# A two-bank maximum and a DMA for the row of maxima in an eight-core attention block

## The chip, the cores and the metric

The kernel runs on the 8 cores of one Trainium2 chip, one image of the batch on each core, with the same program and no traffic between the cores. The metric is the device time of the slowest core in microseconds (us). Before the change it is 529.84 us, the median of 3 runs (529.75 to 531.32).

## The reference, cut to what matters

```python
x = x + conv(_gn(x))                       # group norm, then one attention block, then the residual
qkv = einsum('bnc,cd->bnd', x, qkv_w) + qkv_b          # B=8, N=1024, C=768, 12 heads of 64
q, k = rope(q), rope(k)
attn = softmax(einsum('bhqd,bhkd->bhqk', q * SCALE, k))
out = einsum('bhqk,bhkd->bhqd', attn, v)
y = einsum('bhwc,cd->bhwd', out, proj_w) + proj_b
```

The softmax needs a maximum for each query, which is subtracted ahead of the exponential. All matmuls are done in fp32 accuracy by splitting operands in a high and a low part.

## The kernel before, in words

The 12 heads are worked in 6 **pairs** (p = 0 to 5). A pair has two heads of two query halves of 512 each, so 4 **units** (the row for one unit is 512 queries long), and each unit has 8 key tiles of 128 keys. That makes 32 **steps** in a pair (i = 0 to 31). In step i TensorE does, in this order: `scores` of step i+2 (two matmuls into one of three `st` banks), the **y jobs** of step i, some of the products and transposes that make the next pair's q, k and v (the x plan, in the bank `bx`), and `values` of step i (two matmuls into `u1` and `u2`). ScalarE takes two exponentials from each `st` bank (`exps`), VectorE subtracts one from the other (`p_low`), and GpSimd adds up the exponentials (`add_up`). A matmul of `scores` for step n waits for `p_low` of step n-3.

The **y jobs** share the two PSUM banks of `by` and are of three kinds.

- `max`: scores of 128 queries against 512 keys; VectorE's `maximum` (line 825) reduces the bank to one column of `maxes`. A unit has 8 of them (4 query tiles by 2 key halves), and after the eighth, line 832 folds the pairs of columns to `neg_m`.
- `row`: four matmuls (line 1107) with `neg_m` broadcast as weights turn those 512 numbers, which lie down the partitions, into a row. ScalarE's `minus_max_row` (line 649) copies the row into partition 64 of the query tile `qb`, where the second matmul of `scores` (line 1059) subtracts the maximum from every score: `kb` holds ones in that partition. The first key tile of a unit waits for that copy.
- `sum`: two matmuls with ones (lines 1111 and 1112) add up the softmax denominators of an earlier unit; ScalarE copies one row (line 661) out of the bank.

The jobs stand in one list, `Y_ORDER`, and alternate strictly between the two banks: job n waits until job n-2 has been read (`y_free[bank]`). `Y_PLAN` says by hand which step has which jobs. Each engine works its own instructions strictly in order, so a wait holds up everything behind it on that engine. On VectorE the order in a step is: `unit_sum`, `v_lo` (line 818, which waits for ScalarE's `v_hi`, line 643, which waits for the transposes of v), the maxima of the step, `p_low` of step i+2, then weights and rotary work. On ScalarE it is: `exps` of step i+2, the row's copy, `v_hi`, the sum's copy, and then evacuations, rounding and the split of weights (`split_w`, line 591). All DMAs are issued by SyncE (SP).

Of the kernel before, what the change touches and what calls it, by code (L numbers as in the profile page):

```python
# [126 lines left out]


def y_jobs_at(pair, i):
# [11 lines left out]
    return sorted(named, key=lambda j: j[0] == "row")  # L141
# [30 lines left out]
POOL_SETUP, DVE_SETUP = 6, 6  # L172


def build(nc, xT, wqkv, bqkv, ropeT, wp, bp, out):
# [12 lines left out]
    with ExitStack() as ctx:  # L188
# [87 lines left out]
        last_sum_bank = y_bank(("sum", LAST_UNIT))[0]  # L276
# [19 lines left out]
        y_done, y_free = [sem("y_done0"), sem("y_done1")], [sem("y_free0"), sem("y_free1")]  # L296
# [9 lines left out]
        negm_done = sem("negm_done")  # L306
# [27 lines left out]
        def _(sp):  # L334
# [142 lines left out]
        def _(pool):  # L477
# [33 lines left out]
            def add_up(p, i):  # L511
# [18 lines left out]
                if r == 3:  # L530
                    pool.wait_ge(acc_done, unit * 3 + 3)
                    if unit:

                        bank, n_before = y_bank(("sum", unit - 1))
                        pool.wait_ge(y_done[bank], n_before + 1)
# [51 lines left out]
        def _(act):  # L587
# [132 lines left out]
            minus_max_row(("row", 0, 0, 0))  # L720
# [4 lines left out]
            for p in range(PAIRS):  # L725
                e, nxt, made, turned_v = p + 1, p < LAST, evacuations(p), transposes(p)
                splits = SPLIT_W if p else FIRST_SPLIT_W
                for i in range(TILES):
# [6 lines left out]
                    for j in jobs:  # L735
                        if j[0] == "row":
# [511 lines left out]
```

## Time and profile before

| what | value |
|---|---|
| median of 3 runs | 529.84 us (529.75 to 531.32) |
| the profiled execution | 531.23 us |
| its span on the slowest core (core 3) | 529.5 us (cores: 525.3 to 529.5) |
| mean granted TensorE clock | 0.984 to 0.990 on the eight cores |
| busy PE, DVE, ACT, POOL | 477.8, 420.1, 348.7, 360.4 us |
| one pair in the middle (p = 3) | 277.9 to 347.6 us, 69.7 us long |

TensorE's busy time counts matmuls that overlap: one that shows 0.39 us starts 0.23 us after the one ahead of it. The first five pairs follow one another from about 65 to 415 us with nearly the same pattern, so a stretch read in one of them stands for the others. The last pair has output products in place of the next pair's projections.

### The profile page before, as it was taken

To read this page: it belongs to the slowest core of one execution; us is meant where nothing else is said; L and a number is where in the kernel's file an instruction comes from. 1 tells how busy PE (TensorE), PEld (TensorE's weight loads), DVE (VectorE), ACT (ScalarE), POOL (GpSimd) and SP (SyncE) were. 2 spreads that over 40 slices of the span, in tenths; PEclk is the share of its full clock that TensorE was granted. 3 is DMA by queue.
4 is the path that set the end of the run, shared out by engine and by line. 5 is a ranking of instruction groups with operands and counts; after the bars stand their busy time and mean duration, and the time that the engine had idled before them with its cause. 6 is when DMAs were issued, how large, how long until landed. Compare 5 with 4: busy or idle time off the path is not lost.

```text
span 529.5 us, 7023 instructions; the slowest of 8 cores (525.3 to 529.5 us)
## 1 busy us (share of the span) xinstructions
PE 477.8 (90%) x2086; PEld 371.6 (70%) x2086; DVE 420.1 (79%) x625; ACT 348.7 (66%) x606; POOL 360.4 (68%) x271
## 2 busy tenths in 40 slices
PE   0399999989999999999899999999999728999997
PEld 0288578666887777887778877788777416877785
DVE  5666579988788988779888898878898798575665
ACT  0442368878778687877788697777877928454630
POOL 5100039997769998698998599986989964535620
PEclk9999999999999999999999999999999958999999
DMA  8626721330622335214324235062145632200006
GB/s 208 199 59 141 177 71 30 81 81 21 151 70 71 87 74 121 79 40 121 71 61 110 71 89 121 21 150 70 42 107 172 132 127 107 72 4 1 20 12 238
DMA packets 24229, 48.72 MB, mean 92 GB/s; under 512 B 9344, under 2 KB 9344, under 8 KB 24192
## 3 DMA queue, kind: packets, MB, share of 16 engines
q1 hardware_dynamic: 24192, 48.28, 35.3%
q8 instruction: 17, 0.28, 0.2%
q14 instruction: 20, 0.16, 0.1%
HBM read 19.80 MB, written 3.19 MB: 43 GB/s over the span
## 4 chain that ended last, share of the span: by engine, by line
PE 66%; DVE 12%; issue 9%; ACT 8%; DMA 3%; POOL 1%; SPq 1%; ACTq 0%; DVEq 0%; POOLq 0%
PE bx L996 16%; PE by L1101 7%; PE bx L1014 7%; PE u L1077 6%; PE st L1058 6%; PE st L1059 6%; PE u L1071 6%; PE st L996 4%; DVE maxes L825 3%; DMA att<-xT 2%; ACT st L612 2%; DVE p_lo L804 2%; DVE raw_k L810 2%; PE by L1107 2%; PE st L1014 2%
## 5 line engine op out<-in xcount | busy, mean ns | idle before, releaser
L611 ACT ACTIVATE p_hi<-st 128x512 fp32r<-128x512 f32 x192 | 114.9, 598 | 86.7 <-PE st L1059 84.5
L804 DVE TENSOR_TENSOR p_lo<-st,p_hi 128x512 fp32r<-128x512 f32 x192 | 130.7, 683 | 22.6 <-ACT st L612 21.8
L528 POOL TENSOR_TENSOR acc<-acc,p_hi 128x512 f32<-128x512 f32 x92 | 126.5, 1396 | 27.8 <-ACT p_hi L611 23.1
L825 DVE TENSOR_REDUCE maxes<-by 128x1 f32<-128x512 f32 x192 | 124.7, 683 | 25.3 <-PE by L1101 25.2
L612 ACT ACTIVATE st<-st 128x512 f32<-128x512 f32 x192 | 114.5, 596 | 0.0
L523 POOL TENSOR_TENSOR acc<-p_hi 128x512 f32<-128x512 f32 x46 | 62.9, 1386 | 49.3 <-ACT p_hi L611 49.3
L1077 PE MATMUL u<-p_lo,vs 128*128 128x512 f32 x192 | 77.9, 406 | 5.2 <-DVE p_lo L804 3.7
L1071 PE MATMUL u<-p_hi,vs 128*128 128x512 f32 x192 | 77.7, 405 | 1.5 <-issue 1.5
L1058 PE MATMUL st<-qa,ka 128*128 128x512 f32 x192 | 76.2, 397 | 2.6 <-ACT qb L649 2.6
L1101 PE MATMUL by<-ka,qa 128*128 128x512 f32 x184 | 65.2, 408 | 13.6 <-DVE maxes L825 13.1
L1059 PE MATMUL st<-qb,kb 128*128 128x512 f32 x192 | 75.7, 394 | 0.0
L996 PE MATMUL bx<-xn_hi,w_hi 128*128 128x512 f32 x174 | 68.5, 394 | 0.2 <-DVE w_lo L793 0.2
L996 PE MATMUL bx<-xn_lo,w_hi 128*128 128x512 f32 x174 | 68.3, 392 | 0.0
L996 PE MATMUL bx<-xn_hi,w_lo 128*128 128x512 f32 x174 | 68.2, 392 | 0.0
L1101 PEld LDWEIGHTS by<-ka,qa 128*128 128x128 f32 x184 | 35.0, 190 | 28.5 <-DVE maxes L825 20.8
L1077 PEld LDWEIGHTS u<-p_lo,vs 128*128 128x128 f32 x192 | 36.7, 191 | 18.4 <-DVE p_lo L804 7.6
L541 POOL TENSOR_TENSOR sum_lo<-acc_sum,sum_hi 128x512 fp32r<-128x512 f32 x23 | 31.1, 1351 | 22.1 <-ACT sum_hi L677 21.8
L1058 PEld LDWEIGHTS st<-qa,ka 128*128 128x128 f32 x192 | 36.4, 190 | 11.8 <-issue 4.7
L1071 PEld LDWEIGHTS u<-p_hi,vs 128*128 128x128 f32 x192 | 36.6, 191 | 9.6 <-issue 3.2
L1059 PEld LDWEIGHTS st<-qb,kb 128*128 128x128 f32 x192 | 36.4, 189 | 8.0
L996 PEld LDWEIGHTS bx<-xn_hi,w_hi 128*128 128x128 f32 x174 | 32.7, 188 | 8.6 <-ACT raw_k L625 0.7
L996 PEld LDWEIGHTS bx<-xn_hi,w_lo 128*128 128x128 f32 x174 | 32.7, 188 | 7.1
(211 smaller groups left out, 802.8 us busy)
## 6 DMA issues: line engine op xcount, KB each, us to landing
w_raw<-wqkv SPq DMA_DIRECT2D x16, 384.0 KB, 3.7
ka<-k_hi SPq DMA_DIRECT2D x24, 256.0 KB, 4.3
att<-xT SPq DMA_DIRECT2D x6, 512.0 KB, 9.4
rot<-raw_q SPq DMA_DIRECT2D x48, 64.0 KB, 2.0
qa<-q_hi SPq DMA_DIRECT2D x12, 256.0 KB, 3.0
qb<-q_hi SPq DMA_DIRECT2D x12, 256.0 KB, 3.7
qa<-raw_q SPq DMA_DIRECT2D x12, 256.0 KB, 4.3
kb<-raw_k SPq DMA_DIRECT2D x12, 256.0 KB, 4.4
```

Of the source, the lines that this page charges most:

```text
L523: m = g.tensor_tensor(acc[:, j], p_hi[:, j], p_hi[:, 2 + j], ALU.add)
L528: m = g.tensor_tensor(acc[:, j], acc[:, j], p_hi[:, 2 * r + j], ALU.add)
L611: a.activation(p_hi[:, k], st[:, n % ST], ACT.Exp, scale=SCALE).then_inc(hi_done, 1)
L612: a.activation(st[:, n % ST], st[:, n % ST], ACT.Exp, scale=SCALE).then_inc(exp_done, 1)
L804: v.tensor_tensor(p_lo[:, n % (KT // 2)], st[:, n % ST], p_hi[:, i % KT], ALU.subtract).then_inc(lo_done, 1)
L825: v.tensor_reduce(maxes[:, i // 2, i % 2:i % 2 + 1], by[:, bank], AX.X, ALU.max, negate=True).then_inc(y_free[bank], 1)
L996: return t_.matmul(bank, wt[:, t * P:t * P + P], xt[:, t * N + half * Q:t * N + half * Q + Q], start=i == 0, stop=i == PROD - 1)
L1058: t_.matmul(st[:, n % ST], ka[h][:, key], qa[h][:, qs], start=True, stop=False)
L1059: t_.matmul(st[:, n % ST], kb[h][:, key], qb[h][:, qs], start=False, stop=True).then_inc(st_done, 1)
L1071: t_.matmul(u1[:], vs[h][:, k, 0:2 * D], p_hi[:, k], start=k == 0, stop=k == KT - 1)
L1077: t_.matmul(u2[:], vs[h][:, k, D:3 * D], p_lo[:, n % (KT // 2)], start=k == 0, stop=k == KT - 1).then_inc(pv_done, 1)
L1101: m = t_.matmul(by[:, bank], queries[:, qt * P:qt * P + P], keys[:, kh * Q:kh * Q + Q], start=True, stop=True)
```

## The change

A `max` job becomes two matmuls, one into each bank, with the same 128 queries against both key halves. One reduction over 1024 elements writes its column of `neg_m` directly: 4 jobs in a unit instead of 8, and the folding reduction goes. The 128 queries of a job are every fourth one of the half (`half * Q + i : ... : 4`), so that partition p holds four neighbouring queries and the 128 by 4 numbers of `neg_m` are the row of 512 in order. The `row` job goes with its four matmuls and ScalarE's copy. In its place ScalarE issues a DMA of 2 KB from `neg_m` to partition 64 of `qb`, in the step that `ROWS` names (4, 12, 20 and 28; the row of the next pair's first unit was in step 29 before). Since a job takes both banks, every y job now waits for all earlier maxima (`y_free`) and all earlier sums (`sum_free`). Only the second matmul of a unit's first `scores` waits for the row (`row_load`), and the first maximum of a unit waits on VectorE until the last row has left `neg_m`.

```diff
+ROWS = {4: (0, 0, 1), 12: (0, 1, 0), 20: (0, 1, 1), 28: (1, 0, 0)}
...
-    0: [mx(0, 1, 0), mx(0, 1, 1)], 1: [mx(0, 1, 2), mx(0, 1, 3)], 2: [mx(0, 1, 4), mx(0, 1, 5)],
-    3: [mx(0, 1, 6), mx(0, 1, 7)], 4: [row(0, 1)], 5: [mx(1, 0, 0)], 6: [("sum", -1)], 7: [mx(1, 0, 1)],
-    8: [mx(1, 0, 2)], 9: [mx(1, 0, 3), mx(1, 0, 4)], 10: [mx(1, 0, 5)], 11: [mx(1, 0, 6), mx(1, 0, 7)],
-    12: [row(1, 0)], 13: [("sum", 0), mx(1, 1, 0)], 14: [mx(1, 1, 1)], 15: [mx(1, 1, 2), mx(1, 1, 3)],
-    17: [mx(1, 1, 4), mx(1, 1, 5)], 19: [mx(1, 1, 6), mx(1, 1, 7)], 20: [row(1, 1)], 23: [("sum", 1)],
-    25: [mx(0, 0, 0, 1), mx(0, 0, 1, 1)], 26: [mx(0, 0, 2, 1), mx(0, 0, 3, 1)],
-    27: [mx(0, 0, 4, 1), mx(0, 0, 5, 1)], 28: [mx(0, 0, 6, 1), mx(0, 0, 7, 1)], 29: [("sum", 2), row(0, 0, 1)],
+    0: [mx(0, 1, 0)], 1: [mx(0, 1, 1)], 2: [mx(0, 1, 2)], 3: [mx(0, 1, 3)],
+    5: [mx(1, 0, 0)], 6: [("sum", -1)], 7: [mx(1, 0, 1)], 9: [mx(1, 0, 2)], 11: [mx(1, 0, 3)],
+    13: [("sum", 0)], 14: [mx(1, 1, 0)], 15: [mx(1, 1, 1)], 17: [mx(1, 1, 2)], 19: [mx(1, 1, 3)],
+    23: [("sum", 1)], 25: [mx(0, 0, 0, 1)], 26: [mx(0, 0, 1, 1)], 27: [mx(0, 0, 2, 1)], 28: [mx(0, 0, 3, 1)],
+    29: [("sum", 2)],
...
-            def minus_max_row(job):
...
-                a.copy(qb[h][D:D + 1, half * Q:half * Q + Q], by[D:D + 1, bank]).then_inc(y_free[bank], 1)
+            def minus_max_row(e, h, half):
+                act.wait_ge(y_free, OTHERS_BEFORE["max", e, h, half, 3] + 1)
+                a.dma_start(qb[h][D:D + 1, half * Q:half * Q + Q].bitcast(fp32), neg_m[:].bitcast(fp32)).then_inc(row_load, 16)
...
-                v.tensor_reduce(maxes[:, i // 2, i % 2:i % 2 + 1], by[:, bank], AX.X, ALU.max,
-                                negate=True).then_inc(y_free[bank], 1)
-                if i == 7:
...
-                    v.tensor_reduce(neg_m[:], maxes[:], AX.X, ALU.min).then_inc(negm_done, 1)
+                dve.wait_ge(y_done, Y_AT[job] + 1)
+                unit = job[1] * UNITS + 2 * job[2] + job[3]
+                if i == 0 and unit:
+
+                    dve.wait_ge(row_load, unit * 16)
+                v.tensor_reduce(neg_m[:, i:i + 1], by[:].rearrange("p a q -> p (a q)"), AX.X, ALU.max,
+                                negate=True).then_inc(y_free, 1)
...
                 t_.matmul(st[:, n % ST], ka[h][:, key], qa[h][:, qs], start=True, stop=False)
+                if k == 0:
+
+                    pe.wait_ge(row_load, (p * UNITS + u) * 16 + 16)
...
-                bank, n_before = y_bank(j)
-                if n_before:
-                    pe.wait_ge(y_free[bank], n_before)
+                if OTHERS_BEFORE[j]:
+                    pe.wait_ge(y_free, OTHERS_BEFORE[j])
+                if SUMS_BEFORE[j]:
+                    pe.wait_ge(sum_free, SUMS_BEFORE[j])
...
-                    qt, kh = half * 4 + i // 2, i % 2
-                    m = t_.matmul(by[:, bank], queries[:, qt * P:qt * P + P], keys[:, kh * Q:kh * Q + Q],
-                                  start=True, stop=True)
-                elif j[0] == "row":
-                    _, e, h, half = j
-                    pe.wait_ge(negm_done, e * UNITS + 2 * h + half + 1)
-                    for i in range(4):
-                        m = t_.matmul(by[:, bank, i * P:i * P + P], neg_m[:, i:i + 1].to_broadcast([P, P]),
-                                      ident_r[:], start=True, stop=True)
+                    for kh in range(HALVES):
+                        m = t_.matmul(by[:, kh], queries[:, half * Q + i:half * Q + Q:4], keys[:, kh * Q:kh * Q + Q],
+                                      start=True, stop=True)
```

The order of the instructions moves at three places that the prediction speaks of. First, TensorE in steps 4 to 6 of pair 3: the transposes of v (`bx<-ident,raw_v`), the row, the first maximum of the next unit (`by<-ka,qa`) and the sum (`by<-sum_hi,ones`); `u` is `values`, `st` is `scores`. Before:

```order
L1041 MATMUL bx<-ident,raw_v 128x64 x7
L1107 MATMUL by<-ident_r,neg_m 128x128 [waits negm_done,y_free0]
L1107 MATMUL by<-ident_r,neg_m 128x128 x3
L1071 MATMUL u<-p_hi,vs 128x512 [waits hi_done]
L1077 MATMUL u<-p_lo,vs 128x512 [waits lo_done]
L1058 MATMUL st<-qa,ka 128x512 [waits lo_done]
L1059 MATMUL st<-qb,kb 128x512
L1101 MATMUL by<-ka,qa 128x512 [waits set1_k_load,set1_q_load,y_free1]
L1071 MATMUL u<-p_hi,vs 128x512 [waits hi_done]
L1077 MATMUL u<-p_lo,vs 128x512 [waits lo_done]
L1058 MATMUL st<-qa,ka 128x512 [waits y_free0,kb0_load,lo_done,set0_k_load,set0_q_load]
L1059 MATMUL st<-qb,kb 128x512
L1111 MATMUL by<-sum_hi,ones 128x512 [waits sumlo_done,y_free0]
```

With the change:

```order
L1029 MATMUL bx<-ident,raw_v 128x64 x7
L1060 MATMUL u<-p_hi,vs 128x512 [waits hi_done]
L1066 MATMUL u<-p_lo,vs 128x512 [waits lo_done]
L1044 MATMUL st<-qa,ka 128x512 [waits lo_done]
L1048 MATMUL st<-qb,kb 128x512
L1091 MATMUL by<-ka,qa 128x512 [waits set1_q_load,set1_k_load,sum_free,y_free]
L1091 MATMUL by<-ka,qa 128x512
L1060 MATMUL u<-p_hi,vs 128x512 [waits hi_done]
L1066 MATMUL u<-p_lo,vs 128x512 [waits lo_done]
L1044 MATMUL st<-qa,ka 128x512 [waits kb0_load,lo_done,set0_k_load,set0_q_load]
L1048 MATMUL st<-qb,kb 128x512 [waits row_load]
L1095 MATMUL by<-sum_hi,ones 128x512 [waits sumlo_done,sum_free,y_free]
```

The four row matmuls are gone, and the sum, which waited for the row's bank to be read, now waits for the maximum that was issued four matmuls earlier.

Second, VectorE in steps 3 to 5 of the same pair: `maxes<-by` or `neg_m<-by` is a maximum, `p_lo` is `p_low`, `vs<-bx,vs` is `v_lo`. Before:

```order
L825 TENSOR_REDUCE maxes<-by 128x1 [waits y_done0]
L825 TENSOR_REDUCE maxes<-by 128x1 [waits y_done1]
L832 TENSOR_REDUCE neg_m<-maxes 128x4 [waits y_free0,y_free1]
L804 TENSOR_TENSOR p_lo<-st,p_hi 128x512 [waits pv_done,exp_done]
L818 TENSOR_TENSOR vs<-bx,vs 128x8x64 [waits vhi_done]
L804 TENSOR_TENSOR p_lo<-st,p_hi 128x512 [waits pv_done,exp_done]
L825 TENSOR_REDUCE maxes<-by 128x1 [waits y_done1]
```

With the change:

```order
L823 TENSOR_REDUCE neg_m<-by 128x1 [waits y_done]
L799 TENSOR_TENSOR p_lo<-st,p_hi 128x512 [waits pv_done,exp_done]
L813 TENSOR_TENSOR vs<-bx,vs 128x8x64 [waits vhi_done]
L799 TENSOR_TENSOR p_lo<-st,p_hi 128x512 [waits pv_done,exp_done]
L823 TENSOR_REDUCE neg_m<-by 128x1 [waits row_load,y_done]
```

The maximum of step 5 keeps its place behind `v_lo` and a `p_low`, and waits for the row's DMA too.

Third, ScalarE in steps 28 to 30 of pair 3: the split of weights (`w_hi<-w_raw`), the row, `v_hi` (`vs<-bx`). Before:

```order
L611 ACTIVATE p_hi<-st 128x512 [waits acc_done,pv_done,st_done]
L612 ACTIVATE st<-st 128x512
L591 ACTIVATE w_hi<-w_raw,rstd 128x768 [waits x_done,w_load]
L611 ACTIVATE p_hi<-st 128x512 [waits acc_done,pv_done,st_done]
L612 ACTIVATE st<-st 128x512
L649 CAST qb<-by 1x512 [waits y_done1]
L643 CAST vs<-bx 128x8x64 [waits pv_done,x_done]
```

With the change:

```order
L611 ACTIVATE p_hi<-st 128x512 [waits acc_done,pv_done,st_done]
L612 ACTIVATE st<-st 128x512
L647 DMA qb<-neg_m 1x128x4 [waits y_free]
L591 ACTIVATE w_hi<-w_raw,rstd 128x768 [waits x_done,w_load]
L611 ACTIVATE p_hi<-st 128x512 [waits acc_done,pv_done,st_done]
L612 ACTIVATE st<-st 128x512
L643 CAST vs<-bx 128x8x64 [waits pv_done,x_done]
```

The row's DMA stands one step earlier than the copy did, ahead of the split of weights, and waits for the maximum of the same step.

## Rows read from the trace of the kernel before

**Rows 1.** The page: the span, and each engine's busy time with share and instructions.

```profile
span 529.5 us, 7023 instructions; the slowest of 8 cores (525.3 to 529.5 us)
PE 477.8 (90%) x2086; PEld 371.6 (70%) x2086; DVE 420.1 (79%) x625; ACT 348.7 (66%) x606; POOL 360.4 (68%) x271
```

**Rows 2.** The page: the chain of waits that ended last, by engine and by line.

```profile
PE 66%; DVE 12%; issue 9%; ACT 8%; DMA 3%; POOL 1%; SPq 1%; ACTq 0%; DVEq 0%; POOLq 0%
PE bx L996 16%; PE by L1101 7%; PE bx L1014 7%; PE u L1077 6%; PE st L1058 6%; PE st L1059 6%; PE u L1071 6%; PE st L996 4%; DVE maxes L825 3%; DMA att<-xT 2%; ACT st L612 2%; DVE p_lo L804 2%; DVE raw_k L810 2%; PE by L1107 2%; PE st L1014 2%
```

**Rows 3.** Timeline of pair 3, steps 2 to 6: start, length, instruction [idle before <-releaser].

```profile
280.39 0.63 PE L1101 MATMUL by<-ka,qa 128*128 128x512 f32 x2
282.23 0.62 PE L1101 MATMUL by<-ka,qa 128*128 128x512 f32 x2
...
284.67 0.60 PE L1041 MATMUL bx<-ident,raw_v 64*128 64x64 f32 x7
284.98 0.59 ACT L612 ACTIVATE st<-st 128x512 f32<-128x512 f32 x1
285.20 0.66 PE L1107 MATMUL by<-ident_r,neg_m 128*128 128x128 f32 x4
285.70 0.44 PE L1071 MATMUL u<-p_hi,vs 128*128 128x512 f32 x1
285.90 0.58 ACT L649 CAST qb<-by 1x512 fp32r<-1x512 f32 x1 [0.32 <-PE by L1107]
286.68 0.39 PE L1101 MATMUL by<-ka,qa 128*128 128x512 f32 x1
...
287.12 0.69 DVE L818 TENSOR_TENSOR vs<-bx,vs 128x512 fp32r<-128x512 f32 x1 [2.37 <-ACT vs L643]
287.82 0.39 PE L1111 MATMUL by<-sum_hi,ones 128*128 128x512 f32 x1
288.33 0.68 DVE L825 TENSOR_REDUCE maxes<-by 128x1 f32<-128x512 f32 x1
```

**Rows 4.** Groups of instructions by line: busy us, mean ns of one, idle before it.

```profile
L825 DVE TENSOR_REDUCE maxes<-by 128x1 f32<-128x512 f32 x192 | 124.7, 683 | 25.3 <-PE by L1101 25.2
L832 DVE TENSOR_REDUCE neg_m<-maxes 128x4 fp32r<-128x8 f32 x24 | 3.9, 162 | 0.8
L1101 PEld LDWEIGHTS by<-ka,qa 128*128 128x128 f32 x184 | 35.0, 190 | 28.5 <-DVE maxes L825 20.8
```

**Rows 5.** Timeline before the first pair: a subtraction over 1024 elements on VectorE.

```profile
58.52 1.22 DVE L814 TENSOR_TENSOR raw_k<-raw_k,k_hi 128x1024 fp32r<-128x1024 f32 x1
```

**Rows 6.** The smallest transfers: size and us to landing; then SP's issue, ns min/median/max.

```profile
cols<-t SPq DMA_DIRECT2D x46, 2.0 KB, 1.7
reciprocals<-cols_inv SPq DMA_DIRECT2D x11, 4.0 KB, 1.4
...
L376 SPq DMA_DIRECT2D cols<-t x46: 463/546/1414, 97.4 to 502.7; - x46
```

**Rows 7.** Timeline of pair 3, steps 28 to 32.

```profile
337.85 0.60 ACT L612 ACTIVATE st<-st 128x512 f32<-128x512 f32 x1
338.02 1.28 DVE L825 TENSOR_REDUCE maxes<-by 128x1 f32<-128x512 f32 x2
338.37 0.92 ACT L591 ACTIVATE w_hi<-w_raw,rstd 128x768 fp32r<-128x768 f32 x1
340.92 0.58 ACT L649 CAST qb<-by 1x512 fp32r<-1x512 f32 x1 [0.66 <-PE by L1107]
341.75 0.47 PE L1058 MATMUL st<-qa,ka 128*128 128x512 f32 x1 [0.35 <-ACT qb L649]
342.73 0.60 ACT L611 ACTIVATE p_hi<-st 128x512 fp32r<-128x512 f32 x1
```

**Rows 8.** Timeline of the last pair, step 1: one VectorE and one GpSimd instruction.

```profile
422.05 10.56 DVE L856 TENSOR_TENSOR w_hi<-att,xn_hi 128x512 fp32r<-128x512 f32 x1
429.58 2.48 POOL L528 TENSOR_TENSOR acc<-acc,p_hi 128x512 f32<-128x512 f32 x2
```

More of the change, by code:

```diff
@@ L139, in y_jobs_at @@
         named.append(("sum", LAST_UNIT - 1))
-    return sorted(named, key=lambda j: j[0] == "row")
-Y_ORDER = [("max", 0, 0, 0, i) for i in range(8)] + [("row", 0, 0, 0)]
+    return named
+Y_ORDER = [("max", 0, 0, 0, i) for i in range(4)]
 for _p in range(PAIRS):
     for _i in range(TILES):
-        if (_p, _i) == (LAST, TILES - KT):
-            Y_ORDER.append(("sum", LAST_UNIT))
         Y_ORDER += y_jobs_at(_p, _i)
 Y_AT = {j: n for n, j in enumerate(Y_ORDER)}
+SUMS_BEFORE = {j: sum(i[0] == "sum" for i in Y_ORDER[:n]) for j, n in Y_AT.items()}
+OTHERS_BEFORE = {j: n - SUMS_BEFORE[j] for j, n in Y_AT.items()}
 X_ORDER = [("tr", 0, 0)]
@@ L368, in sums_to_columns @@
                 sp.wait_ge(lorow_done, unit + 1)
-                bank, n_before = y_bank(("sum", unit))
-                sp.wait_ge(y_free[bank], n_before + 1)
+                sp.wait_ge(sum_free, unit + 1)
                 half = unit % HALVES
@@ L532, in add_up @@
                     if unit:
[L534 to L535 removed]
+                        pool.wait_ge(y_done, Y_AT["sum", unit - 1] + 1)
                     g.tensor_tensor(acc_sum[:], acc[:, 0], acc[:, 1], ALU.add).then_inc(fold_done, 1)
@@ L656, in hi_sum_row @@
             def hi_sum_row(unit):
-                bank, n_before = y_bank(("sum", unit))
-                act.wait_ge(y_done[bank], n_before + 1)
+                act.wait_ge(y_done, Y_AT["sum", unit] + 1)
                 rows_free(unit)
                 r = SUM_ROWS[0]
-                a.copy(t1(unit)[r:r + 1, :], by[r:r + 1, bank]).then_inc(y_free[bank], 1)
+                a.copy(t1(unit)[r:r + 1, :], by[r:r + 1, 0]).then_inc(sum_free, 1)
             def unit_out(unit):
@@ L674, in split_sum @@
                 if unit:
-                    bank, n_before = y_bank(("sum", unit - 1))
-                    act.wait_ge(y_done[bank], n_before + 1)
+                    act.wait_ge(y_done, Y_AT["sum", unit - 1] + 1)
                 a.copy(sum_hi[:], acc_sum[:]).then_inc(sumhi_done, 1)
@@ L719, in _ @@
             act.wait_ge(pad_done, 4)
-            minus_max_row(("row", 0, 0, 0))
+            minus_max_row(0, 0, 0)
             v_hi(0, 0)
@@ L734, in _ @@
                     jobs = y_jobs_at(p, i)
-                    for j in jobs:
-                        if j[0] == "row":
-                            minus_max_row(j)
+                    if row_at(p, i):
+                        minus_max_row(*row_at(p, i))
                     if i in turned_v:
@@ L911, in _ @@
                     qk_lo(0, o)
-            for i in range(8):
-                if i == 4:
+            for i in range(4):
+                if i == 2:
                     qk_lo(0, "k")
@@ L958, in _ @@
             v.tensor_tensor(t1(LAST_UNIT)[0:D, :], u1[0:D, :], t1(LAST_UNIT)[0:D, :], ALU.add).then_inc(t2_done, 1)
-            bank, n_before = y_bank(("sum", LAST_UNIT))
-            dve.wait_ge(y_done[bank], n_before + 1)
+            dve.wait_ge(lastsum_done, 1)
             for n, (part, cut) in enumerate(quarters):
                 dve.wait_ge(lastlow_done, n + 1)
-                v.tensor_tensor(last_low[part, :], by[part, bank, cut], last_low[part, :], ALU.add).then_inc(lastden_done, 1)
+                v.tensor_tensor(last_low[part, :], by[part, last_sum_bank, cut], last_low[part, :], ALU.add).then_inc(lastden_done, 1)
             dve.wait_ge(t2_done, PAIRS * UNITS)
@@ L1050, in scores @@
                     pe.wait_ge(kb_load[h], p * 16 + 16)
-                    bank, n_before = y_bank(("row", p, h, half))
-                    pe.wait_ge(y_free[bank], n_before + 1)
                 if n >= ST:
@@ L1168, in _ @@
                             project(o, e, which, first, first + n)
-                    for j in jobs:
-                        if j[0] == "row":
-                            y_job(j)
                     if i % KT:
```

56 lines of the change are left out of this document (22 added, 34 removed).

## The prediction, made blind

> **What bounds the kernel now.** I read the page's busy times first, then the chain of waits, then the timeline of a pair in the middle. TensorE is busy for 90% of the span [rows 1]; since its matmuls overlap, that alone doesn't say that it is the bound. The chain of waits does: 66% of it is TensorE, 12% VectorE, 8% ScalarE [rows 2]. So time taken from TensorE in a pair comes back nearly whole, unless a wait takes its place. The reader should see in the chain that the row matmuls of line 1107 hold 2% of it, and the maxima on VectorE (line 825) 3%.
>
> The timeline then shows how the engines stand to one another [rows 3]. In steps 4 to 6 of pair 3 TensorE runs without a gap: transposes, row, values, scores, maximum at 286.68, sum at 287.82. VectorE is far behind there. It sits idle for 2.37 us, held at the head of its queue by `v_lo`, which waits for ScalarE's `v_hi`, which stands behind the row's copy. Only at 288.33 does it reduce the bank that TensorE filled at 286.68, half a microsecond after TensorE has issued the sum into the other bank. Two banks made that lag free. This is the place to look at.
>
> **The change part by part.** The profiled execution took 531.23 us, of which 529.5 us are the span [rows 1]; it is 1.4 us above the median of the runs shown. I add the terms to 531.2 and take 1.4 us off at the end.
>
> *The row leaves TensorE.* In rows 3 the four matmuls take from 285.20 to the next start at 285.70, 0.50 us. 24 rows of 0.50 would be 12.0 us; the chain gives line 1107 2% of 529.5 us, 10.6 us [rows 2]. I take the chain's: **-10.6 us**, if nothing else holds TensorE there.
>
> *VectorE's own work.* 192 reductions of 683 ns become 96 over 1024 elements [rows 4]. Two in a row take 1.28 us now [rows 7]; the nearest row for 1024 elements is a subtraction of 1.22 us [rows 5], with 1.37 us (twice 683) as the upper end. So 0.06 us is saved for each, 5.8 us in all, and the 24 folds of 162 ns [rows 4] go, 3.9 us. Only what lies on the path counts: VectorE has 12% of the chain [rows 2], which makes about **-1.0 us** of the 9.7 us.
>
> *The sum of step 6 waits for the maximum of step 5.* Every y job now waits for all maxima before it. ScalarE ends its exponentials at 285.57 (284.98 and 0.59), and needs no row any more: it issues the DMA instead of waiting 0.32 us and copying 0.58 us [rows 3]. An issue by SyncE shows as 0.46 to 1.41 us, 0.55 in the middle [rows 6]; on ScalarE it is between next to nothing and that, say 0.1 to 0.55. From the end of the copy (286.48) to the start of `v_lo` (287.12) it took 0.64 us, and from there to the maximum 1.21 us [rows 3]. So `v_lo` starts at 286.3 to 286.8, the maximum at 287.5 to 288.0, it ends 1.22 us later, and the sum starts at 288.7 to 289.2. Without the row it could have started at 287.32. The wait is 1.4 to 1.9 us, and TensorE has everything else queued behind it. I take 1.7 us, nearer to the upper end because the issue by SyncE is the nearest row. Pairs 1 to 5 have this sum: **+8.5 us**. The row of step 4 is issued at 285.6 and lands in 1.4 to 1.7 us [rows 6], by 287.3, just as the second `scores` matmul wants it; even if it is 0.5 us late, the sum behind it waits longer, so it costs nothing more. Nor does the maximum of step 5, which waits for the same landing and isn't at the head of its queue before 287.5.
>
> *The end of a pair.* In step 28 ScalarE is free at 338.45, and the DMA now stands at the head of its queue until the maximum of the same step is reduced [rows 7]. The two maxima ended at 339.30; the one in their place can't have its matmuls run under the reduction before, so I put its end at 339.5. ScalarE waits 1.05 us, issues for 0.1 to 0.55 us, and starts the split of weights at 339.6 to 340.05 in place of 338.37. From that split to the exponential at 342.73 it took 4.36 us, of which 0.66 was waiting for the row and about 0.60 the copy; 3.1 us remain. So that exponential comes at 342.7 to 343.2, 0 to 0.4 us later, and `p_low` and `values` follow it. The row's own landing, by 341.4, is hidden under `scores`, which started at 341.75. Since TensorE gives 0.5 us of row and 0.35 us of waiting away there, which I have counted as gained, the loss against the sum is 0.5 to 1.2 us in each of five pairs, taken as 0.85: **+4.2 us**.
>
> *Steps 0 to 3.* Maxima of one step and the next follow each other at 1.84 us (280.39 to 282.23) [rows 3]. With one set of banks a turn is 0.63 us of matmuls, 1.22 us of reduction and some 0.1 us of signals, 1.95 us. So each of three steps loses about 0.1 us (0 to 0.2), in six pairs: **+1.8 us**, 0 to 3.6. The turn has more room where products lie between the jobs.
>
> *The first row, ahead of the loop.* A landing of 1.4 to 1.7 us, and an issue, take the place of 0.58 us of copy, with TensorE waiting: **+1.0 us**.
>
> *Queues.* The DMA is ScalarE's first; SyncE, GpSimd and their orders keep their work. The transfer shares the DMA engines with SyncE's 256 KB moves, and its landing could stretch as theirs do. The weights of a maximum are now every fourth column. The weight load takes 190 ns [rows 4], matmuls start 0.23 us apart, and the seven transposes, each with a load of 128 columns, take 0.60 us together [rows 3], so the load itself is far shorter than the matmul that hides it. I cost it at nothing; uncovered, a load twice as long would add 0.15 us to each of 192 matmuls.
>
> The Trainium skill speaks against that edit: SBUF — State Buffer, in the section on the DMA port swizzle, says that an access which moves to a new 16-byte line each time pays a penalty, and four fp32 columns are such a step. By it the sum would be up to 28 us higher; by the rows, where the load has room, unchanged. No trace shows a strided load yet.
>
> Sum: -10.6 - 1.0 + 8.5 + 4.2 + 1.8 + 1.0 = +3.9 us. So 531.2 + 3.9 = 535.1 us by the profiled execution, and **533.7 us** against the median. With the lower ends of the debits (7.0, 2.5, 0, 0.8) the sum is -1.3 us, with the upper ends (9.5, 6.0, 3.6, 1.2) +8.7 us, and late landings could add 1 to 2 us.
>
> **The rivals.**
>
> *The rows pay and the sum's wait falls into slack.* Later in a pair the chain passes through VectorE and ScalarE, which hold a fifth of it [rows 2]; if that stretch ends when it did, what TensorE lost in step 6 is forgiven. Then the 8.5 us fall away: 525.2 us, **faster**. It decides at the point where TensorE's delay of some 1.2 us behind step 6 is less than the slack ahead of VectorE's stretch. Against it: TensorE feeds ScalarE and so VectorE in every step, and their work starts later too.
>
> *The long stall of the last pair goes.* One subtraction on VectorE takes 10.56 us there, where its kind takes 0.7, while GpSimd works without a pause until 432.06 (429.58 and 2.48) [rows 8]. Both operands lie in SBUF. If the change shifts the start so that it meets a gap of GpSimd, 9.9 us go: 523.8 us, **faster**. Against it: with the new turn it starts 0.1 to 0.2 us later relative to GpSimd, which has the same queue of ready work. The Trainium skill has a rule for this (SBUF — State Buffer, Who interferes with whom): a VectorE instruction with two SBUF inputs contends with GpSimd's reads, and a reduction never does. The 10.56 us agree with it; whether the stall moves, no trace here shows yet.
>
> *Nothing measurable.* Debits at the lower ends: -1.3 to +1.6 us, about 530 us.
>
> *The strided weight loads show.* If each takes 0.38 us and the next matmul waits for it: 533.7 + 28, 562 us.
>
> *The change doesn't do what it says*: the row arrives by DMA but ScalarE is held as long as by the copy. That is the upper end of the issue cost, inside the forecast.
>
> **How the numbers follow.** The measurement can tell about 0.3%, 1.6 us, from no change. I give the forecast (slower by 1.6 to 10 us) 0.59, the strided loads 0.05, nothing measurable 0.14, the wait falling into slack 0.12, the stall going 0.10. So slower 0.64, same 0.14, faster 0.22. The forecast's own range is 531.5 to 540 us; for 8 in 10 the range takes in "nothing measurable" and the upper part of the fast cases: 525 to 540 us.
>
> **What would show it.** Right: in the profile after, the sum of line 1095 in step 6 waits 1.4 to 1.9 us for a reduction of line 823; the reduction takes about 1.2 us; ScalarE idles about 1 us ahead of its DMA in step 28; a landing near 1.7 us; weight loads near 190 ns. Wrong: no wait at the sum, pairs shorter than 69.7 us, the 10.56 us gone, or spacing above 0.23 us between the two matmuls of a maximum.

## The result and the profile after

Slower: the ratio of the change to before is **1.0223**, with a 95% interval of 1.0204 to 1.0243, from the executions in the faster of the chip's two states (one of the change, 567.14 us, was in the slower one, with a lower granted clock on one die). The medians are 541.96 us (5 executions) and 530.98 us (5), so +11.0 us, where the forecast was 533.7 us with a range of 525 to 540. The sign was forecast; the size was not, and the largest loss came from a term that the forecast had made small. The profiled execution took 542.80 us, with a span of 541.1 us on core 6.

The page of the changed kernel, its span, busy times and chain by engine and by line, then two groups of instructions (busy us, mean ns of one | idle before it), which answer to [rows 1, 2, 4]:

```profile
span 541.1 us, 6769 instructions; the slowest of 8 cores (536.1 to 541.1 us)
...
PE 482.4 (89%) x1990; PEld 374.6 (69%) x1990; DVE 406.2 (75%) x504; ACT 334.4 (62%) x582; POOL 361.6 (67%) x271
...
PE 63%; DVE 18%; issue 9%; ACT 5%; DMA 3%; SPq 0%; POOL 0%; DVEq 0%; ACTq 0%; POOLq 0%
PE bx L984 15%; PE by L1091 9%; DVE neg_m L823 8%; PE bx L1002 7%; PE u L1066 6%; PE u L1060 5%; PE st L1048 5%; PE st L1044 5%; PE st L984 4%; DVE p_lo L799 4%; DMA att<-xT 2%; DVE raw_k L805 2%; PE st L1002 2%; PE u L984 2%; ACT st L612 1%
...
L823 DVE TENSOR_REDUCE neg_m<-by 128x1 fp32r<-128x1024 f32 x96 | 117.3, 1222 | 47.7 <-PE by L1091 47.6
...
L1091 PEld LDWEIGHTS by<-ka,qa 128*128 128x128 f32 x184 | 50.1, 315 | 25.4 <-DVE neg_m L823 21.7
```

VectorE does 14 us less, ScalarE too, yet VectorE's share of the chain rose from 12% to 18%, and the reductions' from 3% to 8%: TensorE now waits for them, and they for TensorE (47.6 us). The reduction takes the 1.22 us forecast. The weight load of a maximum takes 0.31 us, not 0.19.

Where the time went is read from the timeline: the 192 starts of the first `scores` matmul mark the steps. The table gives means over the eight cores of each profiled execution (mean span 527.1 us before, 538.2 us after), the forecast by its own terms beside them. A pair counts here from its first `scores` matmul, so the first two steps in it are steps 30 and 31 of the pair before.

| stretch | before | after | change | forecast |
|---|---|---|---|---|
| first `scores` to step 1 of pair 0 | 4.87 | 8.10 | +3.2 | +1.0 |
| pairs 1 to 4, each | 70.46 | 73.04 | +2.58 | +0.9 |
| of it steps 1 to 3 | 5.77 | 6.65 | +0.88 | +0.3 |
| steps 5 to 8 (the sum) | 8.99 | 10.34 | +1.35 | +1.7 |
| steps 26 to 28 | 5.09 | 6.06 | +0.97 | 0 |
| steps 30 and 31 (end of the pair) | 2.06 | 2.77 | +0.71 | +0.85 |
| steps 4 and 20 (a row each) | 5.80 | 4.91 | -0.89 | -0.88 |
| steps 12 to 15 (a row, and maxima) | 9.01 | 8.97 | -0.04 | -0.44 |
| step 29 (a row) | 3.39 | 3.04 | -0.35 | -0.44 |
| the other steps | 30.35 | 30.29 | -0.06 | -0.2 |
| last pair, to its last `scores` | 92.25 | 89.64 | -2.6 | +0.5 |

**The turn.** Timeline of pair 3, steps 0 to 2 (start, length, instruction, idle before it), which answers to the first of [rows 3]:

```profile
283.64 0.54 PEld L1091 LDWEIGHTS by<-ka,qa 128*128 128x128 f32 x2
283.87 0.63 PE L1091 MATMUL by<-ka,qa 128*128 128x512 f32 x2
284.33 0.39 PE L984 MATMUL bx<-xn_hi,w_hi 128*128 128x512 f32 x1
...
287.74 0.54 PEld L1091 LDWEIGHTS by<-ka,qa 128*128 128x128 f32 x2 [0.25 <-DVE neg_m L823]
287.75 0.85 PE L1091 MATMUL by<-ka,qa 128*128 128x512 f32 x2
288.63 1.23 DVE L823 TENSOR_REDUCE neg_m<-by 128x1 fp32r<-128x1024 f32 x1 [0.35 <-PE by L1091]
289.92 0.87 PE L1091 MATMUL by<-ka,qa 128*128 128x512 f32 x2
290.82 1.23 DVE L823 TENSOR_REDUCE neg_m<-by 128x1 fp32r<-128x1024 f32 x1 [0.36 <-PE by L1091]
```

From one reduction to the next it takes 2.19 us, where I had 1.95 and before it was 1.84. The parts: 1.23 us of reduction, 0.06 us to TensorE, 0.87 us for two matmuls, 0.03 us back. I had 0.63 us for the matmuls. They take 0.63 us only where nothing is awaited: at 283.87 the load had run beside the matmul ahead, and the next matmul starts 0.46 us later. At 287.75 the load starts with the wait's end, and TensorE has nothing to hide it under.

**The sum of step 6, and the end of the pair.** Timeline of pair 3, steps 4 to 6, then of steps 27 to 31 of pair 2, as [rows 3] and [rows 7]:

```profile
295.12 0.59 ACT L612 ACTIVATE st<-st 128x512 f32<-128x512 f32 x1
295.63 0.59 ACT L643 CAST vs<-bx 128x512 fp32r<-128x512 f32 x1
296.26 0.69 DVE L813 TENSOR_TENSOR vs<-bx,vs 128x512 fp32r<-128x512 f32 x1 [1.44 <-ACT vs L643]
297.46 1.22 DVE L823 TENSOR_REDUCE neg_m<-by 128x1 fp32r<-128x1024 f32 x1
298.73 0.50 PE L1095 MATMUL by<-sum_hi,ones 128*128 128x512 f32 x1 [0.83 <-DVE neg_m L823]
```

```profile
276.65 0.59 ACT L612 ACTIVATE st<-st 128x512 f32<-128x512 f32 x1
277.42 1.23 DVE L823 TENSOR_REDUCE neg_m<-by 128x1 fp32r<-128x1024 f32 x1 [0.36 <-PE by L1091]
278.67 0.48 ACTq L647 DMA_DIRECT2D qb<-neg_m  x1
279.25 0.94 ACT L591 ACTIVATE w_hi<-w_raw,rstd 128x768 fp32r<-128x768 f32 x1 [2.01 <-DVE neg_m L823]
...
283.05 0.50 PE L1066 MATMUL u<-p_lo,vs 128*128 128x512 f32 x1 [0.55 <-DVE p_lo L799]
```

Both waits stand where they were forecast. The sum waits 0.83 us, not 1.4 to 1.9, as the DMA's issue in step 4 costs ScalarE nothing: `v_hi` follows the exponential without a gap. The stretch still loses 1.35 us: 0.23 us of it are the second matmul of step 5's maximum, which the forecast left out there. In step 28 ScalarE is idle for 2.01 us, where the forecast had 1.05 us of waiting and 0.1 to 0.55 us of issue. From the end of the exponential (277.24) it waits 1.43 us for the maximum, which the three slow turns ahead of it (0.34 us each) make late. Then it issues, and the split of weights starts 0.58 us after the issue began.

**The start and the last pair.** Timeline around the first `scores`, with two stretches (PE, PEld, DVE, ACT, POOL busy, granted clock, DMA share, GB/s), and of the last pair:

```profile
63.68 0.53 ACTq L647 DMA_DIRECT2D qb<-neg_m  x1
64.23 0.50 PE L1044 MATMUL st<-qa,ka 128*128 128x512 f32 x1
66.94 0.79 PE L1048 MATMUL st<-qb,kb 128*128 128x512 f32 x1 [2.20 <-DMA qb<-neg_m]
...
64.00:67.00 3.00, 0.80 (x7) 0.37 (x4) 1.61 (x2) 0.77 (x2) 0.00 (x0) 0.84 0.65 147
67.00:70.00 3.00, 3.00 (x7) 2.41 (x8) 0.81 (x2) 2.23 (x5) 0.00 (x0) 0.50 0.70 191
```

```profile
436.67 1.29 POOL L541 TENSOR_TENSOR sum_lo<-acc_sum,sum_hi 128x512 fp32r<-128x512 f32 x1
437.05 1.47 DVE L848 TENSOR_TENSOR w_hi<-att,xn_hi 128x512 fp32r<-128x512 f32 x1
...
447.69 2.82 DVE L848 TENSOR_TENSOR q_hi<-att,xn_lo 128x512 fp32r<-128x512 f32 x2
450.44 1.21 DVE L823 TENSOR_REDUCE neg_m<-by 128x1 fp32r<-128x1024 f32 x1
451.70 0.76 PE L1095 MATMUL by<-sum_hi,ones 128*128 128x512 f32 x1 [4.71 <-DVE neg_m L823]
```

The first row needs 3.26 us from issue to the matmul that wants it (the 24 transfers land in 1.9 us in the middle, 4.0 us at most), TensorE waits 2.20 us of it, and the granted clock is then 0.50, the lower of its two levels (1.2 of 2.4 GHz), for the next stretch. The wait is the same on all eight cores (2.18 to 2.24 us), but the clock falls on five of them only: there the stretch at the start takes 8.5 to 9.7 us, on the other three 7.0, where before it was 4.9. In the last pair the subtraction that took 10.56 us [rows 8] takes 1.47 us; but behind it the sum of step 6 waits 4.71 us for a maximum which stands behind two more subtractions.

### The profile page after: what moved, and what is told of

Its sections match the earlier page's. It is cut to its first block, busy times and chain, and to the rows that moved or that the text cites. A ratio compares the mean times of both kernels' runs of the same rounds, so it can differ in the third digit from the quotient of the medians.

```text
span 541.1 us, 6769 instructions; the slowest of 8 cores (536.1 to 541.1 us)
## 1 busy us (share of the span) xinstructions
PE 482.4 (89%) x1990; PEld 374.6 (69%) x1990; DVE 406.2 (75%) x504; ACT 334.4 (62%) x582; POOL 361.6 (67%) x271
## 4 chain that ended last, share of the span: by engine, by line
PE 63%; DVE 18%; issue 9%; ACT 5%; DMA 3%; SPq 0%; POOL 0%; DVEq 0%; ACTq 0%; POOLq 0%
PE bx L984 15%; PE by L1091 9%; DVE neg_m L823 8%; PE bx L1002 7%; PE u L1066 6%; PE u L1060 5%; PE st L1048 5%; PE st L1044 5%; PE st L984 4%; DVE p_lo L799 4%; DMA att<-xT 2%; DVE raw_k L805 2%; PE st L1002 2%; PE u L984 2%; ACT st L612 1%
## 5 line engine op out<-in xcount | busy, mean ns | idle before, releaser
L823 DVE TENSOR_REDUCE neg_m<-by 128x1 fp32r<-128x1024 f32 x96 | 117.3, 1222 | 47.7 <-PE by L1091 47.6
L1048 PE MATMUL st<-qb,kb 128*128 128x512 f32 x192 | 77.1, 402 | 2.2 <-DMA qb<-neg_m 2.2
L1091 PE MATMUL by<-ka,qa 128*128 128x512 f32 x184 | 68.0, 452 | 8.8 <-DVE neg_m L823 8.7
L1091 PEld LDWEIGHTS by<-ka,qa 128*128 128x128 f32 x184 | 50.1, 315 | 25.4 <-DVE neg_m L823 21.7
L984 PEld LDWEIGHTS bx<-xn_lo,w_hi 128*128 128x128 f32 x174 | 33.1, 190 | 7.0
```

The costliest lines, as they stand in the source:

```text
L823: v.tensor_reduce(neg_m[:, i:i + 1], by[:].rearrange("p a q -> p (a q)"), AX.X, ALU.max, negate=True).then_inc(y_free, 1)
L984: return t_.matmul(bank, wt[:, t * P:t * P + P], xt[:, t * N + half * Q:t * N + half * Q + Q], start=i == 0, stop=i == PROD - 1)
L1048: t_.matmul(st[:, n % ST], kb[h][:, key], qb[h][:, qs], start=False, stop=True).then_inc(st_done, 1)
L1091: m = t_.matmul(by[:, kh], queries[:, half * Q + i:half * Q + Q:4], keys[:, kh * Q:kh * Q + Q], start=True, stop=True)
```

## The experiments

Ratios are to the kernel before, measured on the same chip, with 95% intervals; 0.001 is 0.53 us. The changed kernel itself was measured again, beside the sum in step 8 and the three mendings below:

> The changed kernel itself, on the chip of the two others: 540.5 to 543 us, and the long subtraction of the last pair short on every core.

Ratio 1.0202 (1.0174 to 1.0230), as expected; the subtraction took 1.3 to 1.7 us on the eight cores.

### The two halves of the change

Two-bank maxima alone, the row by four matmuls and a copy as before (part of the edit, against the changed kernel):

```diff
+    if row_at(pair, i):
+        named.append(("row", *row_at(pair, i)))
...
-                a.dma_start(qb[h][D:D + 1, half * Q:half * Q + Q].bitcast(fp32), neg_m[:].bitcast(fp32)).then_inc(row_load, 16)
+                a.copy(qb[h][D:D + 1, half * Q:half * Q + Q], by[D:D + 1, 1]).then_inc(row_free, 1)
...
-                        m = t_.matmul(by[:, kh], queries[:, half * Q + i:half * Q + Q:4], keys[:, kh * Q:kh * Q + Q],
+                        m = t_.matmul(by[:, kh], queries[:, half * Q + i * P:half * Q + i * P + P], keys[:, kh * Q:kh * Q + Q],
```

> The other half of the change alone: two-bank maxima, one reduction over 1024 elements and one set of banks, in the step plan of the changed kernel, but with neighbouring queries as weights and every row by TensorE's four matmuls and ScalarE's copy (rows in bank 1, steps 4, 12, 20 and 29). Theory 1 (the two-bank maximum makes the loss): about 2 us a pair more than before and some relief in the last pair, 536 to 546 us. Theory 2 (the loss is the DMA's): 529 to 532 us.

Ratio **1.0255** (1.0231 to 1.0279), theory 1. Pairs 1 to 4 take 73.49 us each, 3.0 us more than before.

The row by DMA alone, on the alternating banks of the kernel before (part of the edit, against that kernel):

```diff
-    3: [mx(0, 1, 6), mx(0, 1, 7)], 4: [row(0, 1)], 5: [mx(1, 0, 0)], 6: [("sum", -1)], 7: [mx(1, 0, 1)],
+    3: [mx(0, 1, 6), mx(0, 1, 7)], 5: [mx(1, 0, 0)], 6: [("sum", -1)], 7: [mx(1, 0, 1)],
...
-                a.copy(qb[h][D:D + 1, half * Q:half * Q + Q], by[D:D + 1, bank]).then_inc(y_free[bank], 1)
+                a.dma_start(qb[h][D:D + 1, half * Q:half * Q + Q].bitcast(fp32), neg_m[:].bitcast(fp32)).then_inc(row_load, 16)
...
-                    m = t_.matmul(by[:, bank], queries[:, qt * P:qt * P + P], keys[:, kh * Q:kh * Q + Q],
+                    m = t_.matmul(by[:, bank], queries[:, half * Q + i // 2:half * Q + Q:4], keys[:, kh * Q:kh * Q + Q],
...
+                    if unit:
+                        dve.wait_ge(row_load, unit * 16)
                     v.tensor_reduce(neg_m[:], maxes[:], AX.X, ALU.min).then_inc(negm_done, 1)
```

> The kernel before, with its 512-key maxima on alternating banks, its fold and its step plan, but with the row carried by ScalarE's DMA (steps 4, 12, 20 and 29) and every fourth query as weights, which the order of the row needs. Theory 1 (the two-bank maximum makes the loss, the row by DMA gains): 521 to 527 us, faster than the kernel before by 3 to 9 us; weight loads of 0.31 us that cost little where the banks alternate. Theory 2 (the DMA on ScalarE and its landing, or the strided loads, make the loss): 531 us or more.

Ratio **0.9947** (0.9926 to 0.9968), a little short of theory 1's gain. Pairs 1 to 4 take 69.20 us each, 1.26 less than before. The two ratios multiply to 1.0201, about the changed kernel's (1.0223 and 1.0202): the two-bank maximum is the loss, and the row by DMA is a gain that it outweighs. The halves don't quite add up, though: +3.03 and -1.26 us a pair make +1.77, where the change costs +2.58. One difference is that the first half has neighbouring queries as weights. In this trace steps 1 to 3 take 5.79 us a pair, as before, with the same strided weights.

### The weights

The changed kernel, then the kernel before, each with the other's choice of queries:

```diff
-                        m = t_.matmul(by[:, kh], queries[:, half * Q + i:half * Q + Q:4], keys[:, kh * Q:kh * Q + Q],
+                        m = t_.matmul(by[:, kh], queries[:, half * Q + i * P:half * Q + i * P + P], keys[:, kh * Q:kh * Q + Q],
```

> The changed kernel with 128 neighbouring queries as weights instead of every fourth one; the row of maxima then reaches the wrong queries of its half, so each query is shifted by another query's maximum. Theory 1 (the load is uncovered): where a maximum waits for the banks its weight load stands behind the wait, so the strided load of 0.31 us shows in full; with 0.19 us the turn from one reduction to the next falls from 2.18 to 2.06 us, and 58 waiting maxima give 4 to 7 us: 535 to 538 us against 542. Theory 2 (only the single set of banks counts): the turn stays at 2.15 to 2.18 us and the time within 1 us of 542. Theory 3 (every strided load costs its 0.12 us, waiting or not): 192 of them, 19 us or more, 523 us or less.

```diff
-                    m = t_.matmul(by[:, bank], queries[:, qt * P:qt * P + P], keys[:, kh * Q:kh * Q + Q],
+                    m = t_.matmul(by[:, bank], queries[:, half * Q + i // 2:half * Q + Q:4], keys[:, kh * Q:kh * Q + Q],
```

> The kernel before with every fourth query as the weights of its 512-key maxima and nothing else; the row then reaches the wrong queries of its half, so each query is shifted by another query's maximum. Theory 1 (a load that runs beside a matmul costs nothing, strided or not): weight loads of 0.31 us and 529 to 532 us. Theory 2 (each strided load costs its 0.12 us): 192 of them, 548 to 555 us.

The first gave 1.0143 (1.0112 to 1.0173), some 3 to 4 us less than the changed kernel: theory 1, with a gain a little under what it expected. The second gave 0.9945 (0.9924 to 0.9966), against theory 2 by far. Timeline of the first on core 4, steps 2 and 3 of pair 3, then the weight loads of the second (ns min/median/max):

```profile
286.29 0.73 PE L1091 MATMUL by<-ka,qa 128*128 128x512 f32 x2
287.06 1.22 DVE L823 TENSOR_REDUCE neg_m<-by 128x1 fp32r<-128x1024 f32 x1 [0.23 <-PE by L1091]
288.34 0.73 PE L1091 MATMUL by<-ka,qa 128*128 128x512 f32 x2
289.10 1.23 DVE L823 TENSOR_REDUCE neg_m<-by 128x1 fp32r<-128x1024 f32 x1 [0.22 <-PE by L1091]
```

```profile
L1101 PEld LDWEIGHTS by<-ka,qa x184: 307/309/330, 65.6 to 474.3; 128*128 128x128 f32 x184
```

With neighbouring queries the turn is 2.04 us: of the 0.24 us that I missed in it, the longer load is 0.13 to 0.15, and the bare fact that a load stands behind a wait the other 0.1. Where banks alternate, the 0.31 us loads change little: pairs 1 to 4 take 70.79 us against 70.46. What shows in the trace for its being faster than before is something else: its long subtraction took 0.73 to 0.76 us on all eight cores (see the last section), and its last pair 86.8 us in place of 92.3. How the loads bring that about is not shown; it counts as luck.

### The place of the sum

```diff
-    5: [mx(1, 0, 0)], 6: [("sum", -1)], 7: [mx(1, 0, 1)], 9: [mx(1, 0, 2)], 11: [mx(1, 0, 3)],
+    6: [("sum", -1)], 7: [mx(1, 0, 0)], 8: [mx(1, 0, 1)], 9: [mx(1, 0, 2)], 11: [mx(1, 0, 3)],
```

> The changed kernel with the maxima of steps 5 and 7 put into steps 7 and 8, so that the sum of step 6 has no unread maximum ahead of it. Theory 1 (the wait of the sum is on the path): 1.3 us in each of pairs 1 to 4 and 3 to 5 us in the last come back: 531 to 537 us. Theory 2 (TensorE's wait falls into slack, or the next maximum waits in its place): 540 to 542 us.

```diff
-    5: [mx(1, 0, 0)], 6: [("sum", -1)], 7: [mx(1, 0, 1)], 9: [mx(1, 0, 2)], 11: [mx(1, 0, 3)],
+    5: [mx(1, 0, 0)], 7: [mx(1, 0, 1)], 8: [("sum", -1)], 9: [mx(1, 0, 2)], 11: [mx(1, 0, 3)],
```

> The changed kernel with the sum of step 6 put into step 8, behind the maximum of step 7; the maxima stay in steps 5, 7, 9 and 11. Theory 1 (only the place of the sum, one matmul pair behind an unread maximum, is bad): steps 5 to 8 of pairs 1 to 4 fall from 10.35 to 9.3 to 9.7 us and the last pair loses its wait of 4.7 us: 532 to 538 us. Theory 2 (one set of banks makes somebody wait wherever the sum stands): steps 5 to 8 stay at 10.0 us or more, 539 to 542 us.

1.0203 (1.0165 to 1.0240) and 1.0249 (1.0210 to 1.0287): by the time, theory 2 both times, and the second may even be a loss. Timeline of the first, pair 3, steps 6 to 8:

```profile
297.35 0.39 PE L1095 MATMUL by<-sum_hi,ones 128*128 128x512 f32 x1
...
300.24 0.83 PE L1091 MATMUL by<-ka,qa 128*128 128x512 f32 x2 [0.17 <-issue]
301.19 1.21 DVE L823 TENSOR_REDUCE neg_m<-by 128x1 fp32r<-128x1024 f32 x1
...
302.45 0.86 PE L1091 MATMUL by<-ka,qa 128*128 128x512 f32 x2
```

The sum waits no more, and steps 5 and 6 of pairs 1 to 4 take 3.48 us in place of 5.04 (slowest cores); but the two maxima now follow each other at a turn of 2.2 us, and steps 7 and 8 take 6.70 in place of 5.31 (0.46 us of each difference are the two matmuls that moved). So in these pairs what the step gains, its neighbours lose.

With the sum in step 8, that step takes 1.3 us more. Step 13, where the next sum stands, takes 1.8 us more, of which steps 14 and 15 give 0.7 back. Pair 3, step 13:

```profile
316.52 0.47 PE L1095 MATMUL by<-sum_hi,ones 128*128 128x512 f32 x1 [1.10 <-POOL sum_lo L541]
```

That sum waits for GpSimd, not for a bank, so the loss in step 13 doesn't speak for theory 2. Against the banks the sum still waits 0.55 us in step 8. The last pair gains in both kernels: it takes 86.4 and 86.3 us, where the changed kernel's two profiled executions took 89.6 and 89.5. The mean span of the first is 1.5 to 2.1 us below theirs, which its ratio can't resolve.

### The end of the pair, and three mendings together

```diff
-ROWS = {4: (0, 0, 1), 12: (0, 1, 0), 20: (0, 1, 1), 28: (1, 0, 0)}
+ROWS = {4: (0, 0, 1), 12: (0, 1, 0), 20: (0, 1, 1), 29: (1, 0, 0)}
```

> The changed kernel with the row of the next pair's first unit issued in step 29 instead of 28, behind the exponentials and not ahead of them. Theory 1 (ScalarE's 2.0 us at the head of its queue set the end of the pair): the 0.7 us that step 31 lost come back in five pairs, and up to as much again: 535 to 539 us. Theory 2 (the row then lands too late): the second matmul of scores waits 0.5 to 1.5 us for the landing, 541 to 545 us.

1.0157 (1.0132 to 1.0182), some 2 to 3.5 us less than the changed kernel. By steps (means over eight cores), step 31 falls from 1.66 to 1.12 us, and step 30, where the landing is awaited in some pairs of both kernels, rises from 1.11 to 1.19; pairs 1 to 4 take 72.43 us in place of 73.04. So theory 1, with part of theory 2's wait.

Together with neighbouring queries and the sum in step 8:

> Three mendings of the changed kernel together: neighbouring queries as weights (the row then reaches the wrong queries of its half), the sum in step 8, the row of the next pair in step 29. Theory 1 (their gains add up, since each removes a wait of its own): the sum of the three single gains against the changed kernel, 4 us, 3 us and that of the sum, 528 to 536 us, so still not faster than the kernel before. Theory 2 (they hide one another): not more than 1 us below the best of the three.

1.0122 (1.0093 to 1.0151). Only about 1 us below the neighbouring queries alone: the gains don't add up, as the sum in step 8 gave none and its loss in step 13 stayed. In the trace the long subtraction was back on two of the eight cores (9.8 and 9.9 us), so how much the other two keep in company stays open.

### The first row

```diff
-            minus_max_row(0, 0, 0)
...
-                if k == 0:
-                    pe.wait_ge(row_load, (p * UNITS + u) * 16 + 16)
+                if k == 0 and p * UNITS + u:
+                    pe.wait_ge(row_load, (p * UNITS + u) * 16)
```

> The changed kernel without the row of the very first unit: its maxima are taken but not carried to the query tile, so this unit subtracts nothing; all other rows stay. Theory 1 (the landing of the first row, which TensorE awaits for 2.2 us, and the lower clock that the trace shows behind that wait, cost 4 to 5 us): 536 to 538.5 us against 542. Theory 2 (only the landing beyond the copy counts, the 1.0 us of the prediction): 540 to 541.5 us.

1.0176 (1.0149 to 1.0203), 1.4 to 2.5 us less: between the theories. The stretch at the start takes 5.11 us, 2.4 to 3.0 us less than in the two profiled executions of the changed kernel, and the clock doesn't fall on any core (the same stretch as above):

```profile
67.00:70.00 3.00, 3.00 (x14) 2.54 (x14) 2.34 (x3) 1.10 (x3) 0.00 (x0) 1.00 0.72 201
```

But 0.3 to 0.6 us goes back in the rest of pair 0, and 0.5 us behind the last `scores`, so the whole price was not 4 us.

On the alternating banks, with the first row by TensorE and ScalarE as before (its maxima with neighbouring queries) and the 23 others by DMA (part of the edit, against the kernel with all 24 by DMA):

```diff
-            minus_max_row(0, 0, 0)
+            bank, n_before = y_bank(("row", 0, 0, 0))
+            act.wait_ge(y_done[bank], n_before + 1)
+            a.copy(qb[0][D:D + 1, 0:Q], by[D:D + 1, bank]).then_inc(y_free[bank], 1)
```

> The kernel of e_dma_row (512-key maxima on alternating banks, rows by ScalarE's DMA) with the very first row by TensorE's four matmuls and ScalarE's copy, as in the kernel before. Theory 1 (the first row by DMA costs some 4 us there too): 522 to 525 us, faster than the kernel before by 5 to 8 us. Theory 2 (the start's loss is made up behind it): 526 to 528 us, as e_dma_row.

**0.9906** (0.9885 to 0.9927), median 525.23 us: theory 1, and the best version here, 5 us faster than the kernel before and some 16 us faster than the change. The mean span of its cores is 520.1 us against 527.1, with the long subtraction still on seven of them.

## Why the forecast had the sign and missed the size

*The row leaves TensorE*: right for steps 4 and 20, 0.44 us each, of which 24 would be 10.6 us. Step 12 gives its share back in steps 14 and 15 of the changed kernel, where two maxima follow each other; with the row by DMA on alternating banks steps 12 to 15 fall from 9.01 to 8.24 us.

*VectorE's own work*: 11.3 us fewer, and no stretch of the table shows a gain from it (the other steps: -0.06 us a pair); its waits rose instead.

*The sum of step 6*: right in mechanism, 1.35 us a pair in place of 1.7: the issue in step 4 costs ScalarE nothing, and the second matmul of the maximum was left out. What I also left out is the last pair, where the same wait is 4.71 us. In pairs 1 to 4 the maxima moved out of step 5 and the sum moved behind step 7 brought no net gain, the second in part for a reason that isn't the banks (step 13). In the last pair they brought 3.0 to 3.4 us, so there the price did belong to the place of the sum.

*Steps 0 to 3*: this is the term that failed. The prediction put a turn at 1.95 us, lost "about 0.1 us" in three steps, +1.8 us in all, and said that "the turn has more room where products lie between the jobs". The turn is 2.19 us, and it holds in steps 26 to 28 too, products or not. In pair 0 the two stretches lose 0.67 and 1.28 us, in pairs 1 to 4 0.88 and 0.97 each, 9.4 us together where I had 1.5; and the turn takes back step 12's row. Those 7.9 us are about the distance of 8.3 us between forecast and result (1.1 us of which is the median before, now 530.98 and not 529.84). That the rest, above all the first row and the last pair, nearly cancels is luck. Behind it stands the sentence that "the load itself is far shorter than the matmul that hides it". That holds where the load can run ahead, and not behind a wait.

The Trainium skill (TensorE: Matmul & The Clock Gate, Step-by-step: what each phase is for) says that the next weights load while a matmul runs. The trace agrees at 283.87 us and shows the limit at 287.75: a load whose matmul waits for a bank starts with it.

*The strided loads*: costed at nothing; the longer load is worth 3 to 4 us in the changed kernel, by the first of the two experiments on the weights, and little with alternating banks (0.33 us a pair). The Trainium skill's rule (SBUF — State Buffer, the DMA port swizzle) that an access to a new 16-byte line each time pays a penalty agrees with the trace in the load's length, 0.31 us against 0.19; the time follows it only where the load is uncovered. The rival at 562 us was wrong.

*The end of a pair*: both parts were larger than forecast, 1.43 us of waiting against 1.05, by the turns, and 0.58 us of issue against 0.1 to 0.55. The price, 0.71 us against 0.85, is nearly right all the same, which is luck: by the forecast's own sum the longer idle would have cost more, and what covered it isn't shown. At the end of pair 4, which has no more weights to split, the price is gone (1.86 us against 2.07 before).

*The first row*: +1.0 us forecast; 3.2 us at the start. The row took 3.26 us, not 1.4 to 1.7, which alone is 2.1 us (the three cores whose clock held). I left out that the granted clock can fall behind such a wait of TensorE: it did on five of eight cores here and on two of eight when the changed kernel was measured again.

*The rivals*: "the long stall goes" came true on all eight cores, against the 0.10 that I gave it, but what step 3 of the last pair gained (13.10 to 4.56 us), step 6 lost again for the most part (2.79 to 9.92 us). "The sum's wait falls into slack" did not: steps 5 to 8 lost 1.35 us a pair that the pair did not make up.

## What to carry to other kernels

Two buffers that take turns hide more than the consumer's time: they also let the next weight load run ahead of its wait. Before folding two small steps of a handshake into one big one, write down the whole loop (wait, load, matmul, reduction, signal) with the load uncovered, and count every place where the loop is the clock. A transfer in place of a copy pays where its landing has cover and where the engine that issues it has other work queued ahead of the issue; the very first one, which has no cover, is better left as it was.

## What the runs showed that was not expected

The 10.5 us subtraction depends on where it falls in GpSimd's queue of work. Two cores of the kernel with the row by DMA on alternating banks, core 3 and then core 1:

```profile
418.14 1.84 POOL L577 TENSOR_TENSOR xn_lo<-rot,xn_hi 128x768 fp32r<-128x768 f32 x1
419.48 10.71 DVE L864 TENSOR_TENSOR w_hi<-att,xn_hi 128x512 fp32r<-128x512 f32 x1
419.94 1.29 POOL L547 TENSOR_TENSOR sum_lo<-acc_sum,sum_hi 128x512 fp32r<-128x512 f32 x1
```

```profile
416.98 1.83 POOL L577 TENSOR_TENSOR xn_lo<-rot,xn_hi 128x768 fp32r<-128x768 f32 x1
418.62 0.74 DVE L864 TENSOR_TENSOR w_hi<-att,xn_hi 128x512 fp32r<-128x512 f32 x1
418.77 1.73 POOL L547 TENSOR_TENSOR sum_lo<-acc_sum,sum_hi 128x512 fp32r<-128x512 f32 x1
```

In all 13 traces (104 cores) a GpSimd instruction is already running when the subtraction starts, and the subtraction ends 0.54 to 0.56 us behind the end of a GpSimd instruction. The only question is of which one. On core 1 it is the one that was running (ended at 418.81), and GpSimd's next takes 1.73 us in place of 1.29. On core 3 it is the last of eight that follow one another without a gap (ended at 429.63). In the four kernels with alternating banks (32 cores), the subtraction took 0.73 to 0.76 us where the running instruction had 0.18 to 0.21 us left, and 10.5 to 11.2 us where it had 0.34 to 1.06 us left. In the changed kernel (16 cores) it starts while the next one, `sum_lo`, runs (0.17 to 0.58 us into it), gets in behind that one and takes 1.3 to 1.7 us. The Trainium skill (SBUF — State Buffer, Who interferes with whom) says that whoever issues first gets the shared ports for the whole instruction and the other blocks. The traces agree where the subtraction waits for the instruction that runs at its start and holds up the next. On core 3 seven GpSimd instructions that started after it went ahead of it, and there the measurement decides. Why VectorE gets in behind one instruction and not behind another stays open, as do the two cores of the three mendings that took 9.8 and 9.9 us although they began 0.45 and 0.33 us into `sum_lo`.

An issue of a DMA by ScalarE shows as 0.48 us on its queue. Where ScalarE has arithmetic to do, the issue costs it nothing: at 294.63 us one ran beside an exponential that began at 294.62 us. Where ScalarE is idle at the wait ahead of the issue, which is so at six of the 24 issues of the changed kernel, its next instruction begins 0.58 to 0.64 us after the issue began.
